# Two-layer graph attention on 128 graphs: a transposing transfer for eight heads, rank passes on quarters of the array, and second-attention values in fp32

### What does this kernel compute?

```python
def gnn0(h_in, adj):                       # 12 heads of 32
    h = einsum('bnd,ade->bane', h_in, W)
    th = tanh(h)
    z = (th . w_src)[n] + (th . w_dst)[m]  # rank-two logits of each head
    p = softmax(where(adj, leaky_relu(z, 0.2), -999))
    feat = elu(einsum('banm,bame->bane', p, h) + b)
    gate = sigmoid(h_in @ H_w.T + H_b)
    return gate * feat + (1 - gate) * h_in

def gnn1(h_in, adj):                       # 6 heads of 64
    q, k, v = h_in @ Wq + bq, h_in @ Wk + bk, h_in @ Wv + bv
    p = softmax(q @ k.T / 8 + where(adj, 0, -9e15))
    return (p @ v) @ Wf + bf

x = x + gnn0(relu(layernorm(x)), adj)
x = x + gnn1(relu(layernorm(x)), adj)
```

### Which lines change?

Eight of the first attention's twelve P are no longer transposed by TensorE: ScalarE makes their fp16 high part from SBUF, GpSimd the low part, and one transposing DMA of 2 x 1024 columns moves both (`p0n` to `p0Ta`). The factor that was applied at the PSUM copy goes into the exponent's bias. The other four heads stay as they were. The rank passes have 26 rows instead of 66, each in its own 32-row quarter of the array and its own bank, one behind the other; this takes three small transfers a graph instead of two and one more pair of small VectorE instructions. The second attention's P and V stay in fp32: six fp32 matmuls replace eighteen fp16 ones, and the two low-part instructions on VectorE go. The gate's combination (`xh`, `eh`, `gated`, `x1`, `x1b`) moves from GpSimd to VectorE, one factor 0.5 is folded into it, and the high part of `cx` moves from ScalarE to GpSimd. `adj` is laid out by rows on the host and loaded for eight graphs at a time. Bank numbers, the order within a step on every engine, and the stage at which some work is done change too.

```diff
 # SyncE
+                    after(sp, "p0Ta_lo", g)
+                    sp.dma_start_transpose(p0Ta[:, g % 2].rearrange("p q a n -> p (q a) n"),
+                                           p0n[:, g % 2].rearrange("p q a n -> p (q a n)")).then_inc(p0Ta_moved[g % 2], 16)
...
 # GpSimd
-                    nc.gpsimd.tensor_tensor(x1b[:, g % 4, :], x1[:, g % 4, :], bfr[:], ALU.add).then_inc(s["x1b"], 1)
-                    nc.gpsimd.tensor_scalar(gb[:, g % 4, :], gb[:, g % 4, :], 1.0, 0.5, ALU.add, ALU.mult).then_inc(s["sg"], 1)
+                    nc.gpsimd.tensor_tensor(p0n[:, g % 2, 1], lk[:, g % 3, 0:2 * AB, :], p0n[:, g % 2, 0], ALU.subtract).then_inc(s["p0Ta_lo"], 1)
+                    nc.gpsimd.tensor_copy(cxn[:, g % 2, 0], cx[:, g % 2, :]).then_inc(s["cx_hi"], 1)
...
 # ScalarE
-                    nc.scalar.mul(p0T[:, g % 2, 0, 0:2 * AB, :], two_banks(B_PTA), PS).then_inc(s["p0Ta_hi"], 1)
-                    nc.scalar.copy(cxn[:, g % 2, 0], cx[:, g % 2, :]).then_inc(s["cx_hi"], 1)
+                    nc.scalar.copy(p0n[:, g % 2, 0], lk[:, g % 3, 0:2 * AB, :]).then_inc(s["p0Ta_hi"], 1)
+                    nc.scalar.copy(p1T[:, g % 2], two_banks(B_P1T, KC)).then_inc(s["p1T"], 1)
...
 # VectorE
-                    nc.vector.scalar_tensor_tensor(p0T[:, g % 2, 1, 0:2 * AB, :], two_banks(B_PTA), PS, p0T[:, g % 2, 0, 0:2 * AB, :], ALU.mult,
-                                                   ALU.subtract).then_inc(s["p0Ta_lo"], 1)
-                    nc.vector.scalar_tensor_tensor(p1T[:, g % 2, 1], two_banks(B_P1T, KC), PS, p1T[:, g % 2, 0], ALU.mult,
-                                                   ALU.subtract).then_inc(s["p1T_lo"], 1)
+                    nc.vector.tensor_tensor(x1b[:, g % 4, :], x1[:, g % 4, :], bfr[:], ALU.add).then_inc(s["x1b"], 1)
+                    nc.vector.scalar_tensor_tensor(x1[:, g % 4, :], eh[:, g % 2, :], 0.5, xh[:, g % 4, :], ALU.mult,
+                                                   ALU.add).then_inc(s["x1"], 1)
+                    nc.vector.tensor_tensor(xh[:, g % 4, :], xin[:, g % 6, :], hq[:, g % 4, :], ALU.add).then_inc(s["xh"], 1)
+                    nc.vector.tensor_tensor(eh[:, g % 2, :], fexp[:, g % 2, :], hq[:, g % 4, :], ALU.subtract).then_inc(s["eh"], 1)
+                    nc.vector.scalar_tensor_tensor(eh[:, g % 2, :], gb[:, g % 4, :], 1.0, eh[:, g % 2, :], ALU.add,
+                                                   ALU.mult).then_inc(s["gated"], 1)
...
 # TensorE
-                    for h in range(0, 2 * AB):
-                        last = nc.tensor.transpose(bank(B_PTA + h // AB, k=AB)[:, h % AB, :], p0[:, g % 2, h, :], ident[:])
-                    last.then_inc(s["p0Ta_mm"], 1)
...
+                    after(pe, "p1T", g)
+                    for h in range(HEADS):
+                        last = mm(ps[:, B_PV1, h * (DH + 1):(h + 1) * (DH + 1)], p1T[:, g % 2, h % 2, h // 2, :], vp[:, g % 3, h, :],
+                                  start=True, stop=True)
...
+                    loaded(pe, dst_flat, g, 2, 3)
+                    for n in range(3):
+                        mm(bank(B_ZZ + n, k=AB), identb[:], maskb[:, g % 6, :].unsqueeze(1).to_broadcast([P, AB, N]), start=True, stop=False)
+                    for n in range(3):
+                        last = mm(bank(B_ZZ + n, k=AB), sdT[32 * n:32 * n + 26, g % 2, :], rows_d[32 * n:32 * n + 26, g % 2], start=False,
+                                  stop=True)
```

More of the change, by code:

```diff
@@ L1 @@
+import math
 from contextlib import ExitStack
@@ L20 @@
 PS = 1024.0
+LN_PS = math.log(PS)
 HS = 1024.0
@@ L38, in program @@
     STEPS = NB + 9
-    assert N == P and KC == 3 and A == 12 and E == 32 and HP == 2
+    assert N == P and NB % 8 == 0 and KC == 3 and A == 12 and E == 32 and HP == 2
     SCALE = float(DH) ** -0.5
@@ L83, in program @@
         sd32 = sb("sd32", [P, 2, 2 * A])
[L84 to L89, removed]
+        sdn = sb("sdn", [P, 2, 120], F16)
+        sdT = sb("sdT", [120, 2, N], F16)
+        rows_d = sb("rows_d", [96, 2, AB, N], F16)
+        lk = sb("lk", [P, 3, A, N])
+        p0n = sb("p0n", [P, 2, 2, 2 * AB, N], F16)
+        p0Ta = sb("p0Ta", [P, 2, 2, 2 * AB, N], F16)
+        p0Tb = sb("p0Tb", [P, 2, 2, AB, N], F16)
         mx0 = sb("mx0", [P, 2, A])
@@ L151, in program @@
         x_loaded = [sem(f"x_loaded{i}") for i in range(6)]
-        adj_loaded = [sem(f"adj_loaded{i}") for i in range(6)]
+        adj_loaded = [sem(f"adj_loaded{i}") for i in range(3)]
+        p0Ta_moved = [sem(f"p0Ta_moved{i}") for i in range(2)]
         h0T_moved = [sem(f"h0T_moved{i}") for i in range(2)]
@@ L187, in _, with load_adj @@
                 sp.dma_start(dst, src).then_inc(w_loaded[n], 16)
+            def load_adj(c):
+                sp.dma_start(adj8[:, 8 * (c % 3):8 * (c % 3) + 8, :],
+                             adj[:, 8 * c:8 * c + 8, :]).then_inc(adj_loaded[c % 3], 16)
+            load_adj(0)
             def body(t):
[L190 to L194, removed]
+                if t % 8 == 0 and t < NB - 8:
+                    after(sp, "mask", t - 9)
+                    load_adj(t // 8 + 1)
+                if 0 <= t - 7 < NB:
+                    g = t - 7
                     after(sp, "h1_lo", g)
@@ L231, in _ @@
             nc.gpsimd.memset(mhalf[:], -0.5).then_inc(setup_pool, 1)
[L232 to L237, removed]
+            pool.wait_ge(setup_pool, 5)
+            nc.gpsimd.memset(src_ones, 1.0).then_inc(setup_pool, 1)
+            nc.gpsimd.memset(hp[:, :, 0], 1.0).then_inc(setup_pool, 1)
+            nc.gpsimd.memset(hp[:, :, 1], 0.0).then_inc(setup_pool, 1)
+            nc.gpsimd.memset(vp[:], 1.0).then_inc(setup_pool, 1)
+            pool.wait_ge(setup_pool, 11)
+            count = 11
             for m in (ident, identb, identh):
@@ L241, in _ @@
                 count += 1
-            for r in range(2):
+            for r in range(6):
                 for i in range(2):
                     nc.gpsimd.affine_select(out=rows_d[:, i], in_=rows_d[:, i], compare_op=ALU.not_equal, fill=1.0,
-                                            base=-(32 * r + A), pattern=[[-1, A], [0, N]],
+                                            base=-(32 * (r // 2) + A * (r % 2) + AB * (r // 2)), pattern=[[-1, AB], [0, N]],
                                             channel_multiplier=1).then_inc(setup_pool, 1)
@@ L253, in body @@
             def body(t):
+                if 0 <= t - 1 < NB:
+                    g = t - 1
+                    after(pool, "h0_hi", g)
+                    nc.gpsimd.tensor_tensor(h0n[:, g % 2, 1], h0[:, g % 3, :], h0n[:, g % 2, 0], ALU.subtract).then_inc(s["h0_lo"], 1)
+                if 0 <= t - 2 < NB:
+                    g = t - 2
+                    after(pool, "th", g)
+                    nc.gpsimd.tensor_tensor(ths[:, g % 2], th[:, g % 2, :].unsqueeze(1).to_broadcast([P, 2, D]), w_ds[:],
+                                        ALU.mult).then_inc(s["ths"], 1)
+                if 0 <= t - 6 < NB:
+                    g = t - 6
+                    after(pool, "ve1", g)
+                    nc.gpsimd.tensor_tensor(rstd[1][:, g % 2, :], ve[1][:, g % 2, :], mhalf[:], ALU.pow).then_inc(s["rstd1"], 1)
+                if 0 <= t - 8 < NB:
+                    g = t - 8
+                    after(pool, "cx", g)
+                    nc.gpsimd.tensor_copy(cxn[:, g % 2, 0], cx[:, g % 2, :]).then_inc(s["cx_hi"], 1)
+                if t < NB:
+                    g = t
+                    after(pool, "ve0", g)
+                    nc.gpsimd.tensor_tensor(rstd[0][:, g % 2, :], ve[0][:, g % 2, :], mhalf[:], ALU.pow).then_inc(s["rstd0"], 1)
                 if 0 <= t - 8 < NB:
@@ L317, in body @@
             def body(t):
-                if 0 <= t - 2 < NB:
-                    g = t - 2
+                if 0 <= t - 3 < NB:
+                    g = t - 3
+                    nc.scalar.activation(lk[:, g % 3, 0:2 * AB, :], two_banks(B_ZZ), ACT.Prelu, scale=inv[:, S_DS:S_DS + 1],
+                                         alpha=SLOPE).then_inc(s["lka"], 1)
+                if t < NB:
+                    g = t
                     after(act, "nmr0", g)
@@ L341, in body @@
                     last.then_inc(s["p1"], 1)
-                if 0 <= t - 3 < NB:
-                    g = t - 3
+                if t < NB:
+                    g = t
+                    after(act, "h0", g)
+                    nc.scalar.copy(h0n[:, g % 2, 0], h0[:, g % 3, :]).then_inc(s["h0_hi"], 1)
+                if 0 <= t - 1 < NB:
+                    g = t - 1
                     after(act, "H_mm", g)
@@ L356, in body @@
-                if 0 <= t - 4 < NB:
-                    g = t - 4
-                    nc.scalar.copy(hp[:, g % 3, 0, :, 0:E], hp32[:, g % 2]).then_inc(s["hp_hi"], 1)
+                if 0 <= t - 7 < NB:
+                    g = t - 7
+                    after(act, "v_mm", g)
+                    nc.scalar.mul(vp[:, g % 3, :, 0:DH], ps[:, B_V, 0:D].rearrange("p (h e) -> p h e", e=DH),
```

(219 more changed lines are left out.)

320 lines of the change are left out of this document (111 added, 209 removed).

### Where does the old version spend its time?

The page is one execution under the profiler, slowest core; times in us unless marked ns, Lnnn a source line. Parts: engine busy times, 40 slices in busy tenths (PEclk is TensorE's granted clock), DMA queues, the critical chain, the costliest instruction groups (busy, mean ns, idle before and its releaser), DMA issues.

```text
span 2043.3 us, 59127 instructions
## 1 busy us (share of the span) xinstructions
PE 1969.2 (96%) x23430; PEld 1479.0 (72%) x23430; DVE 1718.4 (84%) x3501; ACT 1787.3 (87%) x4353; POOL 1630.2 (80%) x1944
## 2 busy tenths in 40 slices
PE   1799999999999999999999999999999999999997
PEld 0477777777777777777777777777777777777775
DVE  6598888888888888888888888888888888888884
ACT  0699999999999999999999999999999999999983
POOL 3588888888888888888888888888888888888873
PEclk7799999999999999999999999999999999999998
DMA  2123233333233233332332332333333323333322
GB/s 102 37 53 73 61 70 72 63 73 67 68 70 65 69 69 65 69 72 62 69 72 62 73 68 65 73 65 69 69 65 69 71 64 69 73 61 72 70 49 55
DMA packets 370929, 136.92 MB, mean 67 GB/s; under 512 B 336608, under 2 KB 369888, under 8 KB 370656
## 3 DMA queue, kind: packets, MB, share of 16 engines
q1 hardware_dynamic: 370656, 133.15, 29.9%
HBM read 31.61 MB, written 25.17 MB: 28 GB/s over the span
## 4 chain that ended last, share of the span: by engine, by line
PE 95%; DVE 1%; ACT 1%; POOL 1%; issue 1%; DMA 0%; POOLq 0%; ACTq 0%
PE ps L611 13%; PE ps L612 12%; PE ps L614 12%; PE ps L649 6%; PE ps L665 5%; PE ps L707 4%; PE ps L622 3%; PE ps L716 3%; PE ps L628 3%; PE ps L722 3%; PE ps L719 3%; PE ps L625 3%; PE ps L606 3%; PE ps L607 3%; PE ps L605 3%; PE ps L681 3%
## 5 line engine op out<-in xcount | busy, mean ns | idle before, releaser
L290 POOL TENSOR_TENSOR ths<-th,w_ds 128x768 f32<-128x768 f32 x128 | 232.8, 1819 | 133.8 <-ACT th L345 133.8
L375 ACT ACTIVATE p<-lk,mx 128x128 f32<-128x128 f32 x1024 | 312.9, 403 | 0.0
L611 PE MATMUL ps<-whi,h0T 128*128 128x384 f16 x768 | 255.2, 333 | 29.8 <-DMA h0T<-h0n 29.8
L612 PE MATMUL ps<-wlo,h0T 128*128 128x384 f16 x768 | 253.6, 331 | 0.0
L278 POOL TENSOR_TENSOR eh<-fexp,hq 128x384 f32<-128x384 f32 x128 | 127.8, 998 | 117.4 <-DVE fexp L566 117.4
L340 ACT ACTIVATE p<-ps,mx 128x128 f32<-128x128 f32 x768 | 209.5, 367 | 7.9 <-DVE mx L578 7.9
L578 DVE TENSOR_REDUCE mx<-ps 128x6 f32<-128x768 f32 x128 | 122.6, 958 | 64.5 <-PE ps L665 64.5
L350 ACT ACTIVATE lk<-ps,inv 128x1024 f32<-128x1024 f32 x128 | 143.0, 1117 | 36.3 <-PE ps L681 36.3
L614 PE MATMUL ps<-whi,h0T 128*128 128x384 f16 x768 | 168.6, 329 | 0.0
L327 ACT ACTIVATE p<-lk,mx 128x128 f32<-128x128 f32 x512 | 162.3, 392 | 0.4 <-DVE mx L561 0.4
L503 DVE TENSOR_REDUCE mx<-lk 128x8 f32<-128x1024 f32 x128 | 154.8, 1209 | 2.1 <-ACT lk L350 2.0
(11 more groups left out here) (158 smaller groups left out, 7785.4 us busy)
## 6 DMA issues: line engine op xcount, KB each, us to landing
xin<-in_x SPq DMA_DIRECT2D x128, 192.0 KB, 2.8
out_x<-res SPq DMA_DIRECT2D x128, 192.0 KB, 2.2
rows_d<-sdT SPq DMA_DIRECT2D x256, 3.0 KB
adj<-in_adj SPq DMA_DIRECT2D x128, 16.0 KB, 2.0
h0T<-h0n SPq DMA_TRANSPOSE x128, 2.8
h1T<-h1n SPq DMA_TRANSPOSE x128, 3.0
cxT<-cxn SPq DMA_TRANSPOSE x128, 2.8
p<-in_W SPq DMA_DIRECT2D x1, 576.0 KB, 4.0
```

Source lines behind the costliest of these rows:

```text
L290: nc.gpsimd.tensor_tensor(ths[:, g % 2], th[:, g % 2, :].unsqueeze(1).to_broadcast([P, 2, D]), w_ds[:], ALU.mult).then_inc(s["ths"], 1)
L375: last = nc.scalar.activation(p0[:, g % 2, h, :], lk[:, g % 2, h, :], ACT.Exp, bias=mx0[:, g % 2, h:h + 1])
L611: mm(dst, xT[:, 0, c, :], whi[:, w, c, :], start=(c == 0), stop=False)
L612: mm(dst, xT[:, 0, c, :], wlo[:, w, c, :], start=False, stop=False)
```

### How fast was the old version?

| quantity | value |
|---|---|
| median of 3 runs | 2046.29 us (2044.0 to 2046.55) |
| profiled execution, its own time | 2045.12 us |
| its span | 2043.3 us |
| TensorE (PE) busy | 1969.2 us, 96% |
| ScalarE (ACT) busy | 1787.3 us, 87% |
| VectorE (DVE) busy | 1718.4 us, 84% |
| GpSimd (POOL) busy | 1630.2 us, 80% |
| the chain that ended last | PE 95%, all others 5% |
| share of 16 DMA engines in the main queue | 29.9% |
| mean granted TensorE clock | 0.985 of full |

### What was predicted before the run?

TensorE was taken as the bound: its step falls 1.1 us to about 14.1, with waits 14.5 instead of 15.2, and 128 times 0.7 us is 90 us, giving 1953 us, 8 times in 10 between 1885 and 2030.

### What happened to the run time?

Faster: a run takes 3.3% less time than it did.

The changed kernel took 1976.47 us (median of 4 runs, 1975.75 to 1979.62) against 2045.91 us for the kernel before (median of 4): a ratio of 0.9665, 95% interval 0.9648 to 0.9682. That is 69.4 us less, or 0.54 us for each of 128 steps.

The account below looks back on a forecast made before the run.

Parts of the forecast that it names:

- The transposes cost 0.93 us a step: On TensorE: the eight fp32 transposes removed occupy 0.93 us from their start to that of the next stage.
- The rank passes in three quarters cost about one pass, saving 0.4 us: On TensorE: three rank passes, 0.65 us together, cost about one pass of 0.22 us side by side; 0.4 us go.
- Six fp32 value matmuls cost about 0.2 us more than eighteen fp16 ones: On TensorE: eighteen value matmuls take 0.56 us, six fp32 ones 0.6 to 0.9 us; 0.2 us charged.
- VectorE rises to about 14.2 us a step, and 0.4 us of waits are left on TensorE: VectorE goes from 13.4 to 14.2 us a step, TensorE to 14.1; some waits put the step at 14.5 us.
- The transposing transfer could hold the queue at 15.9 us a step: DMA queue: 2048-column transfer at 7.5 us, queued with three others, 15.9 us a step, about 2140 us; slower 0.11.

### Why the prediction came out right, and which of its terms were wrong

The forecast was 1953 us, 1885 to 2030, faster; measured were 1976.47 us after 2045.91, a ratio of 0.9665. The main cause of the outcome: the profile shows no gap of TensorE in a steady step (one graph) of either kernel, so its own work sets the time, and its step fell from 15.22 to 14.68 us because the eight transposes that left it were worth more than the fp32 values that came. By the distances between starts, eight transposes were worth 0.93 us, the three overlapping rank passes 0.32 and the small transpose of `sdn` 0.12 (0.17 to 0.05), and the fp32 values gave back 0.78; that sums to 0.59, against 0.54 measured. Of the rest, the mask passes cost 0.09 us more, the projection of V 0.08 less (1.55 to 1.47), and no other stage changed by more than 0.03 (together 0.04 more). 128 x 0.54 us is the 69 us of the result.

- *The transposes cost 0.93 us a step.* Right. With eight transposes put back, the changed kernel took 110.9 us more, 0.87 us a step.
- *The rank passes in three quarters cost about one pass, saving 0.4 us.* Right for the passes themselves: three cost 0.33 us instead of 0.65. Not forecast was that the three mask passes, now one behind the other, cost 0.74 us instead of 0.65, so the two together saved 0.23. With all three rank passes on one quarter they cost 0.75 us, and the kernel took 55.4 us more. The Trainium skill, "TensorEngine Tiling (Array Packing)", section "Key Properties", says that different tiles can work in parallel; the trace agrees, with 0.33 against 0.75 us.
- *Six fp32 value matmuls cost about 0.2 us more than eighteen fp16 ones.* This is the step that failed: the term was 0.78 us, since six fp32 matmuls cost 1.34 us and not 0.6 to 0.9. It was scaled from an fp32 transpose, 0.116 us for 128 columns, as if that were the price of a matmul and 65 columns could only be cheaper. But an fp32 transpose is one record (one entry of the profile) and an fp32 matmul two, each of about the same 0.112 us, so six cost twelve times that. The kernel before already showed the two records, in its products of q and k, six fp32 matmuls in twelve records (0.88 us from start to start, with operands of 64 rows):

```profile
1005.20 0.94 PE L665 MATMUL ps<-qkT 64*128 64x128 f32 x12
```

  The columns hardly enter: with 33 instead of 65 the stage took 1.31 us and the kernel 1974.54 us. With the fp32 values as the only change the kernel before took 91.4 us more, 0.71 us a step. What is fixed in that price the runs do not separate. TensorE's weight loads (PEld) in the kernel after are in line with a load of the 128x128 fp32 operand; the rows are the loads of the values, of an fp32 transpose and of an fp16 projection (columns: busy us, mean ns of one | idle before):

```profile
L701 PEld LDWEIGHTS ps<-vp,p1T 128*128 128x128 f32 x1536 | 181.6, 192 | 1.1 <-ACT p1T L379 1.1
...
L681 PEld LDWEIGHTS ps<-ident,p 128*128 128x128 f32 x768 | 82.0, 141 | 6.4 <-ACT vp L364 2.7
...
L656 PEld LDWEIGHTS ps<-whi,cxT 128*128 128x128 f16 x384 | 37.7, 98 | 25.1 <-issue 0.5
```

  The fp32 load lasts 192 ns for the values and 141 for the transposes, the fp16 one 98. The loads of the values cover 181.6 us, 1.42 us a step, about as long as their stage. The Trainium skill, "TensorE: Matmul & The Clock Gate", section "Weight-path perf modes — Fast Weight Load (FWL) and DoubleRow", says that the Fast Weight Load, a quicker way of reading the weights, is on for 128 weights only where the data is not fp32; the 192 and 141 against 98 ns agree with it, though no run here changes the load alone.
- *VectorE rises to about 14.2 us a step, and 0.4 us of waits are left on TensorE.* VectorE's total came near (149.39 us busy of 152, 14.4 us a step), in part by luck: it started from 13.2 us a step (131.39 of 152) and not 13.4, and rose by 1.3 and not 0.8, with two instructions on 8 and 12 elements a partition at 0.89 and 0.83 us among its new small ones. But there were no such waits: with the dearer fp32 values TensorE needs 14.68 us, more than VectorE. The two errors, 0.6 us too few on the values and 0.4 us too many for waits, nearly cancelled, which is luck; the step came out at 14.68 where 14.5 was forecast. The wait is real one step further on: with fp16 values in the changed kernel (1924.99 us, their low parts left out) TensorE's stage fell by 0.79 us but the step only by 0.40, VectorE was busy for 151.62 of 152 us and took 83% of the chain of work that ended last. With one VectorE pass of 0.84 us taken away as well, TensorE showed no gap again and the kernel took 1884.19 us.
- *The transposing transfer could hold the queue at 15.9 us a step.* It did not. It landed in 4.7 us instead of the 7.5 supposed; with the three others at 2.7 to 2.8 us that is 13.0 us even one behind the other, less than the step. TensorE waited for it twice in the whole span, 3.1 us.

### What carries over to other kernels?

Where the bounding engine has no gap, as here, a change is worth the sum of its stages' start-to-start distances on that engine, and what another engine is spared or given did not enter until that engine was full. Count the records of an instruction before scaling its price: an fp32 matmul of this shape cost two records of 0.112 us at 65 columns and 0.109 at 33, so three fp16 products at 0.031 us each are cheaper than one fp32 product on TensorE, and only VectorE's two spared passes speak for fp32. In this kernel they may speak loudly enough: the two passes took 0.95 and 0.58 us in the kernel before, and on top of VectorE's 14.2 us a step with fp16 values they would make about 15.8 us, more than the 14.68 us of the fp32 values. That is an estimate from these numbers; no run has the changed kernel with fp16 values and their low parts. When two engines are busy for 152.0 and 149.4 of 152 us, a saving on one alone is paid only in part, here 0.40 of 0.79 us, and the next has to be made on both.

### What did the runs show of the hardware?

A VectorE instruction on 8 elements a partition took 0.92 us in one step of the kernel after, and one on 12 elements 0.85 us, each beside a GpSimd instruction that ended within 0.03 us of it. Over the 128 steps they average 894 and 827 ns. Groups by line (busy us, mean ns of one | idle before) and timeline of both engines (start, duration):

```profile
L515 DVE TENSOR_SCALAR mx<-mx 128x8 f32<-128x8 f32 x128 | 114.4, 894 | 0.1
...
L490 DVE TENSOR_TENSOR sdn<-sd,sdn 128x12 f16<-128x12 f32 x128 | 105.9, 827 | 0.1
```

```profile
1005.06 1.18 POOL L321 TENSOR_TENSOR hp<-hp 128x384 f16<-128x384 f32 x1
1005.41 0.85 DVE L490 TENSOR_TENSOR sdn<-sd,sdn 128x12 f16<-128x12 f32 x1
1007.85 1.82 POOL L288 TENSOR_TENSOR ths<-th,w_ds 128x768 f32<-128x768 f32 x1
1008.78 0.92 DVE L515 TENSOR_SCALAR mx<-mx 128x8 f32<-128x8 f32 x1
```

Starting just ahead of the GpSimd instruction instead, the same one on 8 elements took 0.15 us in this step of the run with fp16 values and one VectorE pass less; there that is the exception, the mean being 1.19 us:

```profile
1006.96 0.15 DVE L513 TENSOR_SCALAR mx<-mx 128x8 f32<-128x8 f32 x1
1007.01 1.82 POOL L289 TENSOR_TENSOR ths<-th,w_ds 128x768 f32<-128x768 f32 x1
```

The Trainium skill, "SBUF — State Buffer", section "Who interferes with whom", says that VectorE shares one of its two pairs of ports with GpSimd, that for a VectorE instruction in a two-port mode whoever issues first holds the shared pair for the whole instruction while the other is blocked, and that the order of issue decides who waits. These rows agree with it, but no row shows in which mode the two ran, and no run here moved one of the two alone. If it is so, part of VectorE's 95% is waiting inside its own instructions. In the changed kernel that cost nothing, since TensorE showed no gap.
